# New position weights for the first stage and the chunk loop of a mixture-of-experts and linear-attention kernel

## The edit

Only numbers of the tables change. In the first stage the statistics and the scatters of a group come earlier in the order, the units start at the same place but are spaced 0.24 of a group instead of 0.22, and `low_share` goes from 0.51 to 2.22, by which the plan's test is true for every unit: all low parts of hidden values are made by VectorE, where before every other one was made by GpSimd. Since a paced scatter waits for the down blocks planned before it, the new positions also lower these counts. `count`, `ends`, `slots` and the six held units change their numbers but come in the same order at the end. In the chunk loop the adding of the expert results (`sum`) comes 2.7 chunks earlier, `bias` 1.2 later, `state_wide` 0.8 later, and most other steps move by a tenth or two of a chunk; the routing of the second block has its `rank` and `place` 0.2 and 0.5 later, and the units after the loop start 0.5 later.

```diff
--- before.py
+++ after.py
@@ -105,17 +105,17 @@
          "attend": dict(T=(5, 6, 7), O=(4,), R=(4,), W=(0,), D=(1,))}
 
 
-WHEN = dict(scores=-0.12, mask=0.21, select=0.34, turn_copy=-0.15, back=0.88, attend=1.2, proj=-1.99, rope=-1.53, v_copy=-1.51, rope_sum=-1.02,
-            turn=-0.5, values=0.52, ocopy=0.92, wo_turn=1.48, wo_copy=1.61, state=0.34, phi_exp=-1.02, state_sum=0.51, state_scale=1.0,
-            state_wide=1.21, wo=1.86, phi=-0.8, wo_add=2.36, tile_stats=-8.46, tile_stats2=2.51, sum=-11.6, bias=-0.24, stats=-5.43, power=-4.84,
-            scale=-4.66, xt=-4.36, xt_copy=-4.08, xt_low=-3.85, beta=-3.09, beta_tanh=-2.69, beta_decay=-2.63, decay=-2.47, decay_read=-2.06)
-WHEN2 = dict(stats=5.66, power=6.06, scale=6.34, xt=6.56, xt_copy=6.95, xt_low=6.61, gap=0.01, rout=7.09, rout_copy=7.45, rturn=7.37, top=7.88,
-             top_tanh=8.19, rank=8.63, place=8.62, scatter=9.93, every=1.08)
-FEED = dict(split=-1.62, split_every=0.28, stats=-2.91, power=-2.74, scale=-2.4, half=0.03, xt=-2.05, xt_copy=-2.09, xt_low=-2.06, gap=0.13,
-            rout=-1.57, rout_copy=-1.55, rturn=-1.36, top=-1.41, top_tanh=-0.81, rank=-0.71, place=-0.78, scatter=-0.45, every=0.2, unit=-1.37,
-            unit_every=0.22, table=3.74, ends=-3.71, slots=-1.85, blank=-1.74, fixed=3.74, low_share=0.51, held=0.21, held_every=0.22)
+WHEN = dict(scores=-0.08, mask=0.32, select=0.69, turn_copy=-0.23, back=0.89, attend=1.24, proj=-1.98, rope=-1.55, v_copy=-1.51, rope_sum=-1.05,
+            turn=-0.51, values=0.55, ocopy=0.85, wo_turn=1.34, wo_copy=1.62, state=0.47, phi_exp=-0.88, state_sum=0.59, state_scale=0.97,
+            state_wide=2.01, wo=1.86, phi=-0.58, wo_add=2.34, tile_stats=-9.07, tile_stats2=2.43, sum=-14.28, bias=0.92, stats=-5.37, power=-4.96,
+            scale=-4.55, xt=-4.27, xt_copy=-4.13, xt_low=-3.82, beta=-2.99, beta_tanh=-2.51, beta_decay=-2.52, decay=-2.19, decay_read=-1.81)
+WHEN2 = dict(stats=5.61, power=6.07, scale=6.39, xt=6.8, xt_copy=7.05, xt_low=7.02, gap=0.0, rout=7.13, rout_copy=7.51, rturn=7.49, top=7.71,
+             top_tanh=9.28, rank=8.85, place=9.13, scatter=9.84, every=1.09)
+FEED = dict(split=-1.69, split_every=0.31, stats=-3.65, power=-3.13, scale=-2.37, half=0.11, xt=-1.93, xt_copy=-2.17, xt_low=-2.22, gap=0.06,
+            rout=-1.55, rout_copy=-1.48, rturn=-1.23, top=-1.23, top_tanh=-0.83, rank=-0.85, place=-0.99, scatter=-0.65, every=0.19, unit=-1.36,
+            unit_every=0.24, table=9.89, ends=2.58, slots=3.94, blank=-2.66, fixed=1.23, low_share=2.22, held=5.82, held_every=0.07)
 RAMP = (6, 7)
-UNITS = dict(fill=-11.28, fill_every=0.66, after=32.92, after_every=0.3)
+UNITS = dict(fill=-11.62, fill_every=0.63, after=33.42, after_every=0.34)
 AFTER_UNITS = 14
 OVER = 2
 HOLD = 1
```

## The computation

```python
x = x + 0.5 * ffn(layernorm(x), ...)
x = x + attn(layernorm(x), ...)
x = x + 0.5 * ffn(layernorm(x), ...)

def ffn(x, gate_w, w_gate, w_up, w_down, shgate_w, shw_gate, shw_up, shw_down):   # E=8 experts, K=2 of them
    weights, indices = top_k(softmax(x @ gate_w.T), K)            # weights made to sum to 1
    h = silu(einsum('td,edh->teh', x, w_gate)) * einsum('td,edh->teh', x, w_up)   # H=176
    out = einsum('teh,ehd,te->td', h, w_down, combine)
    sh = silu(x @ shw_gate) * (x @ shw_up) @ shw_down             # shared expert, HS=352
    return out + sigmoid(x @ shgate_w) * sh

def attn(...):   # per head, step by step over the tokens
    S = S * b_t + phi_k v_t;  z = z * b_t + phi_k
    y = (phi_q S) / (phi_q z + EPS)
    return y @ Wo + bo
```

## The kernel as it stood

| | before |
|---|---|
| median of 3 runs | 940.06 us (939.82 to 943.5) |
| profiled execution | 940.73 us, span 939.0 us |
| TensorE (PE) | 832.2 us busy, 89% |
| VectorE (DVE) | 664.8 us, 71% |
| GpSimd (POOL) | 596.8 us, 64% |
| ScalarE (ACT) | 520.4 us, 55% |

### One profiled run, no edit

How to read it: one execution, slowest core, us unless ns; L and a number is a source line. 1 busy time by engine, 2 the same in 40 slices (tenths; PEclk the granted TensorE clock), 3 DMA queues, 4 the chain that set the end, 5 groups by cost and what they waited for, 6 DMA issues and landing times. The chain is left out here.

```text
span 939.0 us, 26887 instructions
## 1 busy us (share of the span) xinstructions
PE 832.2 (89%) x8382; PEld 765.3 (82%) x8382; DVE 664.8 (71%) x2155; ACT 520.4 (55%) x1357; POOL 596.8 (64%) x698
## 2 busy tenths in 40 slices
PE   4769948999999977999999999996889999999795
PEld 3758847999999965787777788875889999999795
DVE  4887754777877456889898888884465777777243
ACT  4654431566666426775867667663423666666231
POOL 3788675577666516766888888783330666676440
PEclk9999988999999988999999999998998999999988
DMA  6746223355544454334436323155114465553799
GB/s 188 223 136 201 77 86 115 106 134 137 134 130 126 98 78 46 42 57 92 100 68 142 97 59 92 67 118 200 60 46 127 120 174 156 150 181 115 124 196 236
DMA packets 79542, 113.50 MB, mean 121 GB/s; under 512 B 9488, under 2 KB 67696, under 8 KB 78256
## 3 DMA queue, kind: packets, MB, share of 16 engines
q0 software_dynamic: 34208, 56.65, 26.0%
q1 hardware_dynamic: 45200, 55.13, 21.2%
HBM read 59.49 MB, written 52.26 MB: 119 GB/s over the span
## 5 line engine op out<-in xcount | busy, mean ns | idle before, releaser
L969 POOL DMA_INDIRECT expert_out<-MEM,YIDX x142 | 147.4, 1038 | 98.5 <-ACT MEM L1109 96.3
L1527 PE MATMUL PSA<-EGUh,MEMR 128*128 x568 | 172.4, 345 | 4.7 <-DVE MEMR L1308 2.8
L935 POOL DMA_INDIRECT expert_rows<-MEM,POSU x128 | 127.8, 999 | 65.4 <-issue 33.8
L1470 PE MATMUL PSA<-MEMR,SGUh 128*128 128x256 f32 x720 | 154.0, 298 | 2.2 <-DVE SGUl L1176 1.8
L1470 PEld LDWEIGHTS PSA<-MEMR,SGUh 128*128 128x128 f32 x720 | 121.1, 194 | 4.9 <-DVE SGUl L1176 2.3
L1077 ACT ACTIVATE MEM<-PSA 128x256 f32<-128x256 f32 (+1 forms) x96 | 36.7, 382 | 140.6 <-PE PSA L1470 76.0
L1527 PEld LDWEIGHTS PSA<-EGUh,MEMR 128*128 128x128 f32 x568 | 102.8, 188 | 7.5 <-issue 6.7
L1470 PE MATMUL PSA<-MEMR,SGUl 128*128 128x256 f32 x360 | 105.5, 293 | 0.0
L1485 PE MATMUL PSA<-SDh,MEMR 128*128 128x256 f32 (+1 forms) x384 | 88.6, 295 | 18.8 <-DVE MEMR L1250 12.0
L1241 DVE TENSOR_TENSOR MEM<-PSA,MEM 128x256 f32<-128x256 f32 (+1 forms) x96 | 40.4, 421 | 77.1 <-ACT MEM L1077 73.2
L1527 PE MATMUL PSA<-EGUl,MEMR 128*128 x284 | 91.5, 322 | 0.0
(11 more groups left out here) (177 smaller groups left out, 2445.7 us busy)
## 6 DMA issues: line engine op xcount, KB each, us to landing
MEM<-expert_rows SPq DMA_DIRECT2D x142, 130.0 KB
X<-expert_out POOLq DMA_DIRECT2D x32, 512.0 KB, 6.3
rows_turned<-EGUl SPq DMA_DIRECT2D x7, 1024.0 KB, 4.0
MEMR<-rows_turned SPq DMA_DIRECT2D x14, 512.0 KB, 5.3
X<-in_L_attn_x SPq DMA_DIRECT2D x8, 512.0 KB, 5.3
X<-in_L_attn_bo POOLq DMA_DIRECT2D x8, 512.0 KB, 9.4
out<-X SPq DMA_DIRECT2D x8, 512.0 KB, 4.7
expert_rows<-FILL SPq DMA_DIRECT2D x30, 130.0 KB
```

Of the source, the lines that this page charges most:

```text
L935: pool.indirect_dma_start(out=rows_d[n.f], out_offset=bass.IndirectOffsetOnAxis(ap=POSU[:, k, i:i + 1], axis=0), in_=XN[n.xn][:, c, :], in ...
L969: pool.indirect_dma_start(out=y_d[f], out_offset=bass.IndirectOffsetOnAxis(ap=YIDX[:, j % 8:j % 8 + 1], axis=0), in_=YS[j % 3], in_offset= ...
L1470: last = mm(t[0:h, w * HALF:(w + 1) * HALF], SGU[b][:, w, k, j * P:j * P + h], XT[slot][a][:, k, hf * HALF:(hf + 1) * HALF], start=i == 0, ...
L1527: last = mm(t[:, 0:2 * HE], XGR[j % 2][a][:, k, :], EGU[b][:, bass.ds(e, 1), k, :], start=i == 0, stop=i == 3 * KD - 1)
```

## Timing with the edit

The kernel needs nearly the same time, 0.36% more.

| | before | changed |
|---|---|---|
| median, 32 runs each, in turns | 943.63 us (939.6 to 948.67) | 947.2 us (941.76 to 952.35) |
| ratio, 95% interval | | 1.0036 (1.0022 to 1.0049) |
| profiled execution | 940.73 us, span 939.0 | 948.97 us, span 947.2 |
| mean granted TensorE clock of it | 0.962 | 0.951 |
| TensorE busy, 8382 matmul instructions | 832.2 us | 841.4 us |

Single runs of one kernel spread over 9 to 11 us here, so the two traces show more (8.2 us) than the medians (3.6 us).

What follows compares the result with a forecast made beforehand. The prediction took a chain through GpSimd to set the first stage's end and TensorE to be nearly full in the chunk loop. Sum: 940 - 7 - 1 - 1 = 931, taken as 932 us, range 922 to 944.

Steps and rivals of the forecast that it cites:

- Seven us saved at the end of the first stage: End of first stage: low parts taken off GpSimd, at most 21 us less in its queue, counted as 7 us saved.
- The hole near 135 us may simply move: First stage, TensorE busy 1.53 of 10 us: partly unexplained idle time that may simply move; no size of its own.
- VectorE gets 17 more low parts at 0.86 us, 14.6 us: First stage: VectorE takes over about 17 low parts, 14.6 us, while already busy 16.2 to 17.8 of 20 us early.
- Zero to one us won in the chunk loop: Chunk loop: TensorE busy 76.2 of 80 us, so another order can move only some 15 us; 0 to 1 won.
- One us won ahead of the second expert loop: After the chunk loop: earlier rank and scatters relative to the units may fill a small hole, 1 us.
- strongest counter-case: First stage, 20 to 120 us: VectorE becomes the bound, half its 14.6 us come through, about 947 us; slower given 0.18.
- The base of the sum: Whole kernel: the 940 us before the change, from which the predicted savings were subtracted.

## Review

### Why the prediction of 932 us (922 to 944) was wrong

**The main cause of the outcome** is VectorE's order in the 34 us between the first expert loop and the chunk loop. There ten units of the shared expert run beside the layer normalization of the attention's first group of tiles. The change plans these units a third of a chunk earlier and leaves the closing of the group's tile statistics nearly where it was, so in VectorE's queue, which works in order, the closing now stands behind the tenth unit's product, a low part and an add. It came 2.4 us after the last tile's statistics instead of 0.1, and TensorE waited 2.4 us instead of 0.7 for the normalized rows and then ran at a granted clock of 0.50 for part of what followed; the stretch took 37.5 us instead of 34.0. The runs bear this out:

- With the new tables of the chunk loop, second routing and units, and the first stage as before, the kernel was 0.68% slower (ratio 1.0068, 1.0043 to 1.0093) and the stretch took 37.4 us.
- With the ten units back at their old positions in that kernel, which changes only VectorE's order and only in this stretch, it was at 1.0023 (1.0001 to 1.0046) with 35.5 us. The two intervals hardly overlap.
- With the position of the attention's tile statistics back too, it was at 1.0014 (0.9998 to 1.0031) with 34.1 us. Again only VectorE's order changes, but in the chunk loop as well.
- In the whole changed kernel these two positions put back gave 1.0018 (0.9999 to 1.0037) with 35.4 us, and the wait of TensorE fell from 2.4 back to 0.7 us. Its interval overlaps that of the change (1.0036, 1.0022 to 1.0049), so for the changed kernel itself the trace shows the mechanism and the times alone do not prove it.

The prediction never priced this stretch: it took "the chunk loop" for the change's second place and looked at 500 to 580 us, the steadiest part. The list of moved steps given ahead of it also leaves out the two positions that mattered here, the ten units (0.34 of a chunk earlier) and the tile statistics (0.61 earlier).

**"Seven us saved at the end of the first stage": the failed step.** The prediction said that low parts taken off GpSimd bring the last scatter forward and that the last scatter sets the start of the expert loop. Neither holds. The last scatter did come earlier, at 152.6 us as the mean of three traces with the whole new first-stage table, against 156.8 in five with the old one; but the low parts did not do it: with every other one back on GpSimd in the changed kernel it was at 151.8 us (151.7 in the changed kernel), and with all of them on VectorE and the old positions at 160.0. And the start did not follow: 169.3 against 169.5 us. In the five traces with the old table the last scatter ranges from 154.0 to 160.0 us and the first expert matmul from 166.6 to 171.6, and the trace with the earliest scatter has one of the latest starts (154.0 and 170.6). TensorE still had shared units to do: in each of ten traces its last down block ended 1.3 to 2.6 us ahead of the first expert matmul (167.9 and 169.3 us in the changed kernel), while the last scatter had been issued 9 to 18 us ahead of it. The new table alone measured 1.0006 (0.9986 to 1.0026), and all low parts on VectorE alone 1.0001 (0.9972 to 1.0029). What the prediction should have asked is what TensorE does in the last 15 us ahead of the expert loop, not only when the rows are there.

**"The hole near 135 us may simply move": right.** It was seen and given a doubt, not a price. Before, a copy on ScalarE waited 7.6 us until 137.5 us with TensorE idle for 6.7, and a later silu waited 6.0 us; after, one silu waits 17.3 us; with the first-stage table alone, two silus wait 11.8 and 5.2 us. In all these cases the trace names no releaser. What it is stays open.

**"VectorE gets 17 more low parts at 0.86 us, 14.6 us": mis-sized.** VectorE's time for them rose by 5.3 us, from 13.8 (16 of them) to 19.1 (32), since each took 596 ns in place of 860. But the mean is not simply due to GpSimd being rid of them: with the share alone changed it was 736 ns, and with the new positions and GpSimd making half of them 598. So the new positions count for more; by which work beside them is not shown. Ahead of the chunk loop, where GpSimd was busy for only 8 to 12 of 27 us, it took 412 ns on average. The Trainium skill ("GPSIMD Engine Reference", Specifications) says that GpSimd shares its SBUF interfaces with VectorE and contends with VectorE instructions that have two SBUF inputs, as these have; the 412 ns against 596 to 860 agree with it, though no run here was made to test it.

**"Zero to one us won in the chunk loop": the size was right.** From first to last projection the loop takes 280.5 us (mean of three traces, old tables) and 279.5 (six, new). What was missed lies at its edges: ahead of it as told, and in its tail from the last projection to the last output product, where all six traces with the new tables show 30.6 to 31.3 us and the four with the old table of the chunk loop 29.8 to 30.1. This 1.0 us was not taken apart.

**"One us won ahead of the second expert loop": wrong in sign.** The prediction had the earlier scatters of the second routing fill a small hole there. The last one came 4 us sooner after the attention's end (40.3 us instead of 44.1), but the second expert loop did not follow it: it started 26.9 us later instead of 21.0. From the attention's last output product to the second expert loop it took 67.0 us (mean of three traces with both late positions) against 64.4 (three, old tables), and 63.8 (three) with the positions put back, at granted clocks of 0.90 to 0.91, 0.94 to 0.98 and 0.93 to 0.97. With the new loop tables it took 67.3 us, with the ten units put back 64.0 and with the tile statistics put back too 63.0. TensorE's instructions are in the same order in these three, and it was busy for 61.1 us in the first and 57.3 in the last (granted clock 0.90 and 0.97), so most of this difference is matmuls run at the lower clock for longer. Why a changed order of VectorE ahead of the chunk loop, some 300 us earlier, should do that is not shown. The three traces with old tables alone range from 61.9 to 66.1 us, so how much of it belongs to the change stays open.

**The range and the strongest counter-case.** The case given for the other side, VectorE as the bound of the first stage at about 947 us, had the right time by the wrong cause, which is luck: the first stage's table alone and all low parts on VectorE alone cost nothing that could be measured. Besides, the three runs of before at hand had a median of 940.06; over 32 runs it was 943.63, with single runs from 939.6 to 948.67. The base of the sum was thus 3.6 us too low on its own.

### What to carry to other kernels

Where each engine works through one list in order, a step moved earlier is not free. It may pass a short step that another engine waits for, as the tenth unit passed the closing of the statistics here; and if it waits itself, for a DMA or another engine, all that stands behind it waits too. So check for every moved step what it passes, what it waits for and what stands behind it, above all in short prologues where the steady pattern doesn't hold yet. Before a shorter chain is given a price, look whether the engine that ends the stage has other work up to that point. Where tables of positions interleave, one of them taken alone may cost more than all together (here 1.2% for the second routing and the late units alone, 0.7% with the new chunk-loop table beside them).

### What the runs showed of the hardware

- A wait of TensorE can cost more than its own length. Between the two traces the same 8382 matmul instructions went from 832.2 to 841.4 us busy, with the mean clock from 0.962 to 0.951; that is 9.2 us more, as against 8.2 us more of span, so TensorE was idle for no longer. In the stretch ahead of the loop, with the new loop tables, 1.7 us more of waiting for the scaled rows (0.69 to 2.40) were followed by eight transposes at 1.94 us and a granted clock of 0.50, in place of 1.06 us at 1.00. The Trainium skill ("TensorE: Matmul & The Clock Gate", Part 1) has the gate in only two states, 1.2 and 2.4 GHz, the lower after idling. The traces agree: the eight transposes ran at one or the other, and the mean of a longer stretch lies between them.
- The low part of one shape (two SBUF inputs, 128 x 256, fp32) took VectorE 596, 598, 736 and 860 ns on average in the first stage of four kernels that differ only in the order of the work around it and in who makes the other low parts, and 412 ns ahead of the chunk loop.
- In the last 45 us ahead of the first expert loop each of the ten traces has 15 to 21 us in which ScalarE waits with no releaser in the records, while GpSimd issues the last scatters. The waits move with the order and do not vanish; what they are is open.
